# Token selection of the first decoder layer: one-hot matmuls replaced by indirect DMA

## The edit

The normed tokens are kept in rows of C + 8 numbers, the last eight of which hold the token's number (`xnr`). GpSimd scatters the 512 rows by rank into a table of 256 rows in DRAM (`sel_dram`), four indirect DMAs of 128 rows each, where rows with a rank of 256 or more are dropped by the bounds check. SyncE loads the table back (`xn_sel`), TensorE turns it with eight transposes, and ScalarE and VectorE split it into high and low parts. x1 of each batch is stored whole to DRAM (`x_mid`), the selected rows of it are fetched by token number with two indirect DMAs (`x_sel`), b2 times the gate is added on GpSimd, VectorE adds the gated result, and two more indirect DMAs write the rows back by token number (`put_back`). No one-hot is made, turned or multiplied. The routing of batch 0 moves from the last cross-attention batch to the second and third: its norm and scores stand on VectorE ahead of the second batch's residual. The weights w2 are loaded in four parts, and the weights of layer 1 earlier.

```diff
-        slot = sb("slot", [P, KEEP])
...
+                def select(b):
+                    for t in range(T):
+                        pool.wait_ge(index_ready, b * T + t + 1)
+                        pool.indirect_dma_start(
+                            sel_dram[b][:, :], bass.IndirectOffsetOnAxis(ap=rank_i[:, t:t + 1], axis=0),
+                            xnr(b)[:, t, :], None, bounds_check=KEEP - 1, oob_is_err=False).then_inc(xn_sel_stored, 16)
+                def fetch(b):
+                    pool.wait_ge(xn_sel_loaded, 16 * (b + 1))
+                    pool.tensor_copy(sh.ids[:, b, :], xn_sel[:, :, C]).then_inc(ids_ready, 1)
+                    pool.wait_ge(ids_ready, b + 1)
+                    pool.wait_ge(x1_stored, 16 * (b + 1))
+                    if b >= 2:
+                        pool.wait_ge(x2_stored[b - 2], 16 * JT)
+                    for j in range(JT):
+                        pool.indirect_dma_start(
+                            x_sel[b % 2][:, j, :], None, sh.x_mid[b][:, :],
+                            bass.IndirectOffsetOnAxis(ap=sh.ids[:, b, j:j + 1], axis=0)).then_inc(x_sel_loaded, 16)
+                    pool.wait_ge(x_sel_loaded, 16 * JT * (b + 1))
+                    if b == 0:
+                        pool.wait_ge(b2_ready, 1)
+                    pool.tensor_tensor(x_sel[b % 2][:, :, :], x_sel[b % 2][:, :, :],
+                                       b2_row[:, :].unsqueeze(1).broadcast_to([P, JT, C]), ALU.add).then_inc(x_sel_ready, 1)
+                def put_back(b):
+                    for j in range(JT):
+                        pool.wait_ge(x2_ready, b * JT + j + 1)
+                        pool.indirect_dma_start(
+                            sh.x_mid[b][:, :], bass.IndirectOffsetOnAxis(ap=sh.ids[:, b, j:j + 1], axis=0),
+                            x_sel[b % 2][:, j, :], None).then_inc(x2_stored[b], 16)
+                def w1_low(k):
+                    pool.wait_ge(w1_hi_ready, k + 1)
+                    pool.tensor_tensor(w1_lo[:, k, :], w1_raw[:, k, :], w1_hi[:, k, :].bitcast(F32),
+                                       ALU.subtract).then_inc(w1_lo_ready, 1)
...
+                w1_low(B - 1)
+                select(0)
+                fetch(0)
+                for b in range(1, B):
+                    select(b)
+                    fetch(b)
+                    put_back(b - 1)
+                put_back(B - 1)
...
+                def store_x1(b):
+                    sp.wait_ge(x1_ready, b * T + T + 1)
+                    sp.dma_start(tiles(sh.x_mid[b]), xres[:, b, :, :]).then_inc(x1_stored, 16)
+                    sp.wait_ge(x1_stored, 16 * (b + 1))
+                def load_selected(b):
+                    sp.wait_ge(xn_sel_stored, 16 * T * (b + 1))
+                    if b >= 1:
+                        sp.wait_ge(xsel_psum, 2 * b)
+                        sp.wait_ge(ids_ready, b)
+                    else:
+                        sp.wait_ge(sig_psum, B * CT_)
+                    sp.dma_start(xn_sel[:, :, :], sel_dram[b].rearrange("(j p) c -> p j c", p=P)).then_inc(xn_sel_loaded, 16)
+                def load_weight(n, b):
+                    sp.wait_ge(xnr_ready, T * (b + 1))
+                    w = (wv, wq, wo, wk)[n]
+                    sp.dma_start(w_in[n][:, :, :], w.rearrange("(t p) c -> p t c", p=P)).then_inc(w_loaded[n], 16)
...
-                sp.wait_ge(sig_psum, B * CT_)
...
+                    if b:
+                        store_x1(b - 1)
+                def load_w2(i):
+                    sp.dma_start(w2_sb[:, 4 * i:4 * i + 4, :], w2[4 * P * i:4 * P * (i + 1), :].rearrange("(f p) c -> p f c", p=P)
+                                 ).then_inc(w2_loaded[i], 16)
+                store_x1(B - 2)
+                sp.wait_ge(ctxT_psum, B * CT_)
+                sp.wait_ge(c_lo_ready, B * T)
+                load_w2(0)
+                load_selected(0)
+                for i in range(1, 4):
+                    load_w2(i)
+                load_weight(0, 0)
+                store_x1(B - 1)
+                for b in range(1, B):
+                    load_weight(b, b)
+                    load_selected(b)
...
-                def gathered_lows(b, banks):
+                def selected_highs(b):
                     for i in range(2):
-                        act.wait_ge(xsel_psum, b * 4 + 2 * i + 2)
...
+                        act.wait_ge(xsel_psum, 2 * b + i + 1)
+                        act.copy(xselT_hi[b % 2][:, 2 * i:2 * i + 2, :], sel_bank(2 * b + i)[:, :]).then_inc(xsel_hi_ready, 1)
...
+                def turn_selected(b):
+                    pe.wait_ge(xn_sel_loaded, 16 * (b + 1))
+                    for i in range(2):
+                        for c in range(2):
+                            for j in range(JT):
+                                mm = pe.transpose(sel_bank(2 * b + i)[:, KEEP * c + P * j:KEEP * c + P * (j + 1)],
+                                                  xn_sel[:, j, (2 * i + c) * P:(2 * i + c + 1) * P], ident[:, :])
+                        mm.then_inc(xsel_psum, 1)
...
-                def gather(b, banks):
...
                 def down(b, pair):
                     pe.wait_ge(h_ready, b * FT + 2 * pair + 2)
+                    if pair == 0 and b:
+                        pe.wait_ge(x2_ready, b * JT)
+                    if b == 0 and pair % 2 == 0:
+                        pe.wait_ge(w2_loaded[pair // 2], 16)
...
-                def feed_forward(b, more):
-                    pe.wait_ge(onehotT_ready, b * JT + JT)
+                def first_up(b):
+                    pe.wait_ge(xsel_hi_ready, 2 * b + 2)
+                    pe.wait_ge(xsel_lo_ready, 2 * b + 2)
+                    up(b, 0)
+                turn_selected(0)
+                pe.wait_ge(w1_lo_ready, CT_)
+                first_up(0)
+                for b in range(B):
                     for pair in range(1, PAIRS):
-                        up(pair)
+                        up(b, pair)
+                        if b + 1 < B and pair == PAIRS - 1:
+                            turn_selected(b + 1)
                         down(b, pair - 1)
-                        if more and pair == 3:
+                        if b + 1 < B and pair == 3:
                             spread_scores(b + 1, psum[4])
-                    if more:
-                        gather(b + 1, psum[4:8])
                     down(b, PAIRS - 1)
-                    if more:
...
+                    if b + 1 < B:
+                        first_up(b + 1)
...
+                def route_stats(link, b):
+                    layer_norm_stats(dve, link, xres[:, b, :, :], stats_r)
+                def route_norm(link, b):
+                    layer_norm_root(dve, link, stats_r, mv_r, var, rstd_r, nr_a, nr_b)
+                    if b:
+                        dve.wait_ge(xn_sel_stored, 16 * T * b)
+                    dve.tensor_scalar(xnr(b)[:, :, C:XW], token[:, :].unsqueeze(2).broadcast_to([P, T, XW - C]), 0.0, None,
+                                      ALU.add).then_inc(link.sem, 1)
+                    link.count += 1
+                    for t in range(T):
+                        dve.tensor_scalar(xnr(b)[:, t, 0:C], xres[:, b, t, :], mv_r[:, t, 0:1], rstd_r[:, t:t + 1],
+                                          ALU.subtract, ALU.mult).then_inc(xnr_ready, 1)
                 def scores(link, b):
                     for t in range(T):
-                        dve.wait_ge(xn_ready, (b + B) * T + t + 1)
-                        link(dve.tensor_tensor_reduce(rank_a[:, :], xn[:, t, :], w_r_row[:, :], 1.0, 0.0, ALU.mult, ALU.add,
+                        dve.wait_ge(xnr_ready, b * T + t + 1)
+                        link(dve.tensor_tensor_reduce(rank_a[:, :], xnr(b)[:, t, 0:C], w_r_row[:, :], 1.0, 0.0, ALU.mult, ALU.add,
                                                       score[:, t:t + 1]))
                     dve.tensor_scalar(score_b[:, :], score[:, :], b_r_col[:, 0:1], None, ALU.add).then_inc(score_ready, 1)
+                def ranks(link, b):
+                    dve.wait_ge(score_row_ready, b + 1)
+                    dve.wait_ge(score_ready, b + 1)
+                    for t in range(T):
+                        link(dve.scalar_tensor_tensor(rank_a[:, :], score_row[:, :], score_b[:, t:t + 1], earlier[:, t, :],
+                                                      ALU.is_equal, ALU.mult))
+                        link(dve.scalar_tensor_tensor(rank_a[:, :], score_row[:, :], score_b[:, t:t + 1], rank_a[:, :],
+                                                      ALU.is_gt, ALU.add, accum_out=rank[:, t:t + 1]))
+                        dve.tensor_copy(rank_i[:, t:t + 1], rank[:, t:t + 1]).then_inc(index_ready, 1)
...
                 def cross_attend(b, more):
                     if more:
                         link = Link(dve, chain_a, CHAIN_A, b + 1)
                         dve.wait_ge(x_loaded, b * 16 + 32)
                         token_stats(link, b + 1)
```

(157 more changed lines are left out.)

110 lines of the change are left out of this document (17 added, 93 removed).

## The computation

```python
x = x + jnp.tanh(g_xattn[0]) * _L0_xattn_ref(_layernorm(x), ctx, ctx)    # sigmoid attention over channels
x = x + jnp.tanh(g_ffn[0]) * _L0_ffn_ref(_layernorm(x), w_r, b_r, w1, b1, w2, b2)
x = x + jnp.tanh(g_xattn[1]) * _L1_xattn_ref(_layernorm(x), ctx, mask, wq, bq, wk, bk, wv, bv, wo, bo)
x = x + jnp.tanh(g_ffn[1]) * _L1_ffn_ref(_layernorm(x), W1, W2)

def _L0_ffn_ref(x, w_r, b_r, w1, b1, w2, b2):
    k = int(l * 0.5)
    scores = jnp.einsum('bld,d->bl', x, w_r) + b_r
    _, idx = jax.lax.top_k(scores, k)
    x_sel = jnp.take_along_axis(x, idx[:, :, None], axis=1)
    h = jax.nn.gelu(jnp.einsum('bkd,df->bkf', x_sel, w1) + b1)     # 512 -> 2048
    out_sel = jnp.einsum('bkf,fd->bkd', h, w2) + b2                # 2048 -> 512
    return jnp.zeros_like(x).at[batch_ix, idx].set(out_sel)
```

## Where the time went without the edit

| | before |
|---|---|
| time, median of 3 (lowest to highest) | 1077.86 us (1075.03 to 1081.53) |
| profiled execution: its own time, its span | 1081.88 us, 1080.1 us |
| TensorE busy | 938.5 us (87%) |
| VectorE busy | 743.1 us (69%) |
| ScalarE busy | 555.1 us (51%) |
| GpSimd busy | 72.6 us (7%) |
| mean granted TensorE clock | 0.957 |
| second batch's cross-attention, 60 to 95 us | TensorE busy 32.38 us, VectorE 28.74 us of 35.00, clock 0.90 |
| feed-forward of the four batches | about 147 to 387 us |
| waits of TensorE for the turned one-hot, before 440 us | 4.2 us in 4 waits, the longest 2.0 |

### Profiler output for the unedited kernel

The page is one execution under the profiler, slowest core; times in us unless marked ns, Lnnn a source line. Parts: engine busy times, 40 slices in busy tenths (PEclk is TensorE's granted clock), DMA queues, the critical chain, the costliest instruction groups (busy, mean ns, idle before and its releaser), DMA issues.

```text
span 1080.1 us, 16123 instructions
## 1 busy us (share of the span) xinstructions
PE 938.5 (87%) x5776; PEld 621.2 (58%) x5784; DVE 743.1 (69%) x1925; ACT 555.1 (51%) x1104; POOL 72.6 (7%) x53
## 2 busy tenths in 40 slices
PE   3999879999999977569989889998989998899567
PEld 2777767767767654356644456644566544566333
DVE  5887863361626058479978688786699796799564
ACT  3444412221212137358854679845689647689243
POOL 4444100000000000000010000010000010000100
PEclk9999989999999998879999999999999999999869
DMA  6331400010203066861017820019420149300001
GB/s 214 117 117 39 156 1 1 32 48 1 78 1 117 1 214 237 192 156 41 2 39 157 195 78 2 4 53 208 128 79 2 40 86 197 108 2 2 1 0 40
DMA packets 45888, 85.99 MB, mean 80 GB/s; under 512 B 7409, under 2 KB 7409, under 8 KB 44785
## 3 DMA queue, kind: packets, MB, share of 16 engines
q1 hardware_dynamic: 42448, 80.24, 26.9%
q0 software_dynamic: 576, 4.19, 1.1%
q10 hardware_dynamic: 2784, 0.54, 0.3%
HBM read 43.01 MB, written 8.39 MB: 48 GB/s over the span
## 4 chain that ended last, share of the span: by engine, by line
PE 33%; DVE 10%; SPq 6%; issue 6%; DMA 5%; ACT 4%; POOL 0%; POOLq 0%; DVEq 0%; ACTq 0%
PE psum L1309 7%; PE psum L1326 6%; PE psum L1284 5%; PE psum L1382 5%; PE psum L1352 5%; SPq L962 5%; DMA k<-k_lo 4%; ACT probs L1110 2%; PE psum L1251 1%; PE psum L1368 1%; DVE amax L1531 1%; SPq L973 1%; DVE probsT L1619 1%; DVE xn L1699 1%; PE psum L1335 1%
## 5 line engine op out<-in xcount | busy, mean ns | idle before, releaser
L1110 ACT ACTIVATE probs<-psum,neg_max 128x512 f32<-128x512 f32 x256 | 174.8, 692 | 32.1 <-DVE neg_max L1593 32.0
L1593 DVE CUSTOM_DVE_ANT_0 psum<-psum,m_in 128x512 f32<-128x512 f32 x256 | 174.0, 702 | 18.5 <-issue 18.5
L1309 PE MATMUL psum<-ident,probs 128*128 128x128 f32 x1024 | 154.0, 274 | 0.0
L1309 PEld LDWEIGHTS psum<-ident,probs 128*128 128x128 f32 x1024 | 127.4, 141 | 21.0 <-issue 3.3
L1284 PE MATMUL psum<-k,q 128*128 128x512 f32 x256 | 125.9, 497 | 13.4 <-ACT probs L1110 8.3
L505 PE MATMUL psum<-w_sb,hT 128*128 128x512 f32 x256 | 115.1, 593 | 0.0
L389 ACT ACTIVATE hT<-psum,b_col 128x256 f32<-128x256 f32 x64 | 26.8, 470 | 136.2 <-PE psum L425 136.2
L1619 DVE COPY probsT<-psum 128x512 f32<-128x512 f32 x128 | 87.7, 685 | 2.6 <-PE psum L1309 2.3
L423 PE MATMUL psum<-xselT_hi,w_hi 128*128 128x256 f32 x256 | 82.8, 323 | 4.2 <-ACT onehotT L383 4.2
L1101 ACT COPY probsT<-psum 128x512 f32<-128x512 f32 x128 | 75.1, 587 | 19.8 <-PE psum L1309 19.8
L945 POOL TENSOR_TENSOR xres<-xres,xn 128x512 f32<-128x512 f32 x16 | 19.9, 1274 | 876.4 <-DVE xn L1699 876.4
(11 more groups left out here) (207 smaller groups left out, 1685.5 us busy)
## 6 DMA issues: line engine op xcount, KB each, us to landing
c_in<-in_ctx_dram SPq DMA_DIRECT2D x8, 1024.0 KB, 5.4
bw_in<-in_L_ffn_W_dram SPq DMA_DIRECT2D x8, 1024.0 KB, 11.2
k<-k_hi SPq DMA_DIRECT2D x32, 256.0 KB, 6.8
k<-k_lo SPq DMA_DIRECT2D x32, 256.0 KB, 8.5
q<-q_hi SPq DMA_DIRECT2D x64, 128.0 KB, 2.7
q<-q_lo SPq DMA_DIRECT2D x64, 128.0 KB, 2.4
xres<-in_x_dram SPq DMA_DIRECT2D x4, 1024.0 KB, 5.3
w_raw<-in_L_ffn_w_dram POOLq DMA_DIRECT2D x4, 1024.0 KB, 5.1
```

The costliest lines, as they stand in the source:

```text
L1110: act.activation(probs[:, u % 4, :], psum[u % SCORE_BANKS][:, :], ACT.Exp, scale=-1.0, bias=neg_max[:, u:u + 1], accum_out=prob_sum[:, nt, ...
L1309: mm = pe.transpose(turn_bank(u)[:, l * P:(l + 1) * P], probs[:, u % 4, l * P:(l + 1) * P], ident[:, :])
L1593: dve.tensor_tensor_reduce(bank[:, :], bank[:, :], m_in[:, nt, :], -1.0, LOWEST, ALU.add, ALU.min, neg_max[:, u:u + 1]).then_inc(masked_re ...
```

## Expected

TensorE was taken to bound layer 0's feed-forward stage; 53 us of removed work and waits against 12 us added (transposes 4.2, stall 5, reserve 3) gave -41 us, so 1037 us, range 1020 to 1052.

## Measured

Run time went down by 3.0%.

The changed kernel took 1045.72 us (median of 4, 1045.51 to 1046.24) against 1078.67 us before (median of 4); the ratio is 0.9704, 95% interval 0.9681 to 0.9728. The prediction was 1037 us, with 1020 to 1052 as its range. The two profiled executions have spans of 1080.1 and 1044.0 us, 36.1 apart; the one of before ran 3.2 us above its median.

What follows compares the result with a forecast made beforehand.

Steps and rivals of the forecast that it cites:

- TensorE bounds the feed-forward stage: Layer 0: TensorE busy 39.27 of 40 us at full clock, so removed matmuls return their time almost one to one.
- 20.6 us for the gather and 3.9 us a batch for the scatter: Feed-forward stage, layer 0: removed gather is 11.1 + 9.5 us, removed scatter 15.7 us for four batches.
- the wait of 6.4 us ahead of the first gather: Before the feed-forward stage: this TensorE wait goes with the gather, part of 53 us saved.
- the DMA route has some 25 us of each batch and is hidden: Next batch's ranks, four indirect stores and load back get some 25 us of the 60 us batch; most likely hidden.
- batch 0's routing, moved into a busy stretch of VectorE: Its 10.3 us of VectorE work precede the second batch's residual, where about 6 us are left; 5 us of stall.
- the last batch gives back its scatter (3.9 us) and the wait ahead of it (2.2 us): End of layer 0: the removed scatter and TensorE's wait ahead of the last one both count as saved.
- the way to the slow side: Indirect stores and load back take some 40 us, TensorE stalls about 15 in three batches, put-back open: about 1085; slower 0.04.
- 4.2 of waits: Feed-forward stage, layer 0: TensorE's waits for the turned one-hot, 4.2 us, go with the removed work.
- reserve for late arrivals and the clock: Added to the sum without a particular place: 3 us for late arrivals and a shifted clock.

## Looking back

### Why the prediction was right, and where it was off

The main cause of the gain is TensorE work taken out of a stage that TensorE bounds: the matmuls that gathered and scattered tokens. Put back alone, with nobody reading their results (three of the four gathers and all four scatters), they delayed the start of layer 1 by 27.2 us, of the 36.1 us between the two spans, and a feed-forward batch took 59.09 instead of 51.50 us, against 59.96 before. The whole kernel then took 1077.1 us, a ratio of 1.0005 to the kernel before. That includes some 5 us more in layer 1 that nothing here explains, so the equal total is in part chance. The direction and the mechanism were forecast; the time, 1045.7 us, came out 8.7 us above the forecast of 1037 us.

- Forecast: TensorE bounds the feed-forward stage, so removed matmuls count in full. Right. The stage of four batches fell from 233.9 to 204.6 us, and TensorE was busy without a gap in it afterwards. Of the 8.46 us that a later batch lost, 7.59 came back with the matmuls. The rest, 0.9 us, is near the size of its wait for the turned one-hot (2.2 us in the three later batches).
- Forecast: 20.6 us for the gather and 3.9 us a batch for the scatter, 9.1 us a batch. Oversized. The two cost 7.59 us a batch, and 7.9 us when they are read from start to start in the trace of before (4.2 and 3.6). The busy time of a line also counts the tails of overlapped matmuls (a mean of 293 to 319 ns with a step of some 120), and the stretch from the start of the first to the end of the last scatter matmul includes one such tail. The 20.6 us also hold the first gather, which took 5.4 us, in part at a granted clock of 0.50 (141 to 143 us). Over three batches that is 4.5 us too much.
- Forecast: the wait of 6.4 us ahead of the first gather goes. Right. From the last cross-attention matmul to the first up matmul the kernel took 13.8 us before and 2.9 after.
- Forecast: the DMA route has some 25 us of each batch and is hidden. Right in effect. Scatter by rank and load back took 11.3 us and were ready 7 us before TensorE turned the table. In batch 0 the table came only as TensorE reached it (139.50 and 139.57 us). TensorE never waited for it.
- Forecast: batch 0's routing, moved into a busy stretch of VectorE, stalls TensorE for 5 us at the residual. The net cost was near (the cross-attention stage grew by 5.9 us), by luck, as the wait was another one. TensorE waited 9.9 us for a sigmoid low part, because a chain of VectorE operations that takes 2.8 us alone took 11.2 us while GpSimd subtracted beside it. With GpSimd's subtractions moved later the wait was 1.5 us, and the kernel gained 6.0 us by the medians (1039.67 against 1045.72) and 4.2 by the ratios to the kernel before. With VectorE's order changed instead, the collision fell on other operations and the kernel took 1047.85 us. The Trainium skill, page "SBUF — State Buffer", section "SBUF: two separate sides", says that VectorE and GpSimd share one pair of ports as an exclusive lock: when a VectorE operation needs the pair, as one in a two-port mode does, or one with two inputs in SBUF beside a GpSimd operation that reads SBUF, the second to come blocks until the first has finished. This trace agrees: here 0.16 us of a VectorE operation with two SBUF inputs became 4.47 beside a GpSimd operation of 4.49.
- Forecast: the last batch gives back its scatter (3.9 us) and the wait ahead of it (2.2 us). This step failed. The end of layer 0 became only 1.8 us shorter, as two indirect DMAs by GpSimd now close it: without them layer 1 started 5.1 us earlier and the kernel took 1039.76 us. The put-back in the open was named only as part of the way to the slow side, with no price in the sum.

By stage, the forecast's terms and what was measured between the profiled executions:

| stage | forecast | measured |
|---|---|---|
| cross-attention | +5 us | +5.9 us |
| to the first up matmul (6.4 of wait, a quarter of the gather) | -11.6 us | -10.9 us |
| feed-forward (three gathers and scatters, 4.2 of waits) | -31.4 us | -29.4 us |
| end of layer 0 (scatter and wait) | -6.1 us | -1.8 us |
| reserve for late arrivals and the clock | +3 us | |
| layer 1 | 0 | +0.1 us |
| sum | -41 us | -36.1 us |

The end of layer 0 is the largest miss. In the feed-forward stage the matmuls were oversized by 4.5 us, and more than half of that was made good by what was not forecast. Three batches of matmuls (22.8 us) and the waits (4.2 us) leave 2.4 of the 29.4 us. The kernel before ran 3.4 us of its first feed-forward batch at a granted clock of 0.50, just behind its wait of 2.0 us, and the changed kernel ran the whole stage at 1.00; at half the clock that is 1.7 us. The medians are 33 us apart and not 36, the profiled execution of before having run 3.2 us above its median.

Open stays why layer 1, left as it was, took 5 us more in the profiled execution with the matmuls put back, and why the granted clock was lower behind the stretch where the stall had moved (mean 0.88 to the end of cross-attention) or gone (0.91) than in the changed kernel (0.97); what earlier starts won was partly lost again there.

### What to carry to other kernels

Price removed matmuls by the step from start to start of a run of them, not by the busy time of a line. Where selection by one-hot matmuls fills a bound TensorE, a route through DRAM by indirect DMA pays as long as the other work of a batch hides it, as here, but its last DMA stands in the open at the end of a block. Before a chain of small VectorE operations is moved, look at what GpSimd does in that stretch: each operation can wait for a whole one of GpSimd's, and changing VectorE's order alone only handed the collision on here.

### What the runs showed of the hardware

- A VectorE operation on 128x4 numbers takes 0.16 us, and 1.2 or 4.47 us beside a GpSimd subtraction of 1.2 or 4.49 us. A multiply-reduce over 128x512 took 1.66 instead of 0.69 us there. GpSimd is held up too: four of its subtractions took 10.34 us beside such VectorE operations, and 5.02 us beside the small ones.
- An indirect DMA of 128 rows occupies GpSimd for 1.0 to 1.5 us. From the first of four by rank to the loaded table 11.3 us passed.
- A block whose last work is an indirect DMA by GpSimd ended 4.5 us after the issue of that DMA began and 3.5 us after it was over (348.40, 349.36 and 352.88 us). Before, with a 1 MB store by SyncE at its end, layer 1 began 1.0 us after the issue of the store began (388.14 to 389.12 us).
- The granted clock fell to 0.50 while TensorE waited and stayed there past the end of the wait: in the changed kernel from 72.4 to 82.6 us, with a wait of 9.9 us (68.4 to 78.3), and with VectorE's order changed from 79.0 to 92.6 us, with a wait of 9.5 us (77.9 to 87.4).
